# The last layer norm of a two-layer cross-attention kernel: normalising on ScalarE with a scale and a bias, instead of on VectorE

### What does this kernel compute?

```python
def _L1_xattn_ref(q, k, v, Wq, bq, Wk, bk, Wv, bv, Wo, bo, ln_g, ln_b):
    ...
    attn = jax.nn.softmax(scores, axis=-1)
    out = jnp.einsum('bhqk,bkhd->bqhd', attn, v_).reshape(b, lq, V_DIM)
    out = out @ Wo + bo
    resid = q[..., :V_DIM] if V_DIM < Q_DIM else q
    x = resid + out
    mu = jnp.mean(x, axis=-1, keepdims=True)
    var = jnp.mean(jnp.square(x - mu), axis=-1, keepdims=True)
    return (x - mu) / jnp.sqrt(var + LN_EPS) * ln_g + ln_b
x = _L0_xattn_ref(x, ctx_1024, ...)
x = _L1_xattn_ref(x, ctx_1024, ctx_1024, ...)
```

### Which lines change?

In the last stage the two `yhat` instructions of a unit go from VectorE, where they were a subtraction and a multiplication by two columns, to ScalarE, as activations with the scale `rstd` and a bias. VectorE makes that bias, `centre` = -mean x rstd, in one instruction on 112x2 elements at the place in its step where it normalised before. ScalarE's two activations stand in its step i behind the read of `aoT` for unit i + 1. A semaphore `centre_done` is added between them, and `centre` is a new pair of tiles.

```diff
+    centre = two("centre", [PT, UP])
...
-    def normalise(dve, i, u):
+    def centres(dve, i, u):
         dve.wait_ge(*done("rs", i))
         if i >= 2:
-            dve.wait_ge(*done("gained", i - 2))
+            dve.wait_ge(*done("xh", i - 2, UP))
+        nc.vector.scalar_tensor_tensor(out=centre[u][:, :], in0=mv[u][:, :, 0], scalar=-1.0, in1=rstd[u][:, :],
+                                       op0=ALU.mult, op1=ALU.mult).then_inc(m["centre_done"], 1)
+
+    def normalise(act, i, u):
+        act.wait_ge(*done("centre_done", i))
+        if i >= 2:
+            act.wait_ge(*done("gained", i - 2))
         for p in range(UP):
-            nc.vector.tensor_scalar(yhat[u][:, p, :], y[u][:, p, :], mv[u][:, p, 0:1], rstd[u][:, p:p + 1],
-                                    ALU.subtract, ALU.mult).then_inc(m["xh"], 1)
+            nc.scalar.activation(yhat[u][:, p, :], y[u][:, p, :], ACT.Identity, bias=centre[u][:, p:p + 1],
+                                 scale=rstd[u][:, p:p + 1]).then_inc(m["xh"], 1)
...
         if layer == 0 and has(-1):
             high_queries(act, i - 1, 1 - u)
+        elif layer == 1 and has(0):
+            normalise(act, i, u)
...
         elif layer == 1 and has(0):
-            normalise(dve, i, u)
+            centres(dve, i, u)
```

More of the change, by code:

```diff
@@ L1443, in after_cross @@
     names = ["turned", "rden_done", "ao_done", "ao_tr", "aoT_done", "proj", "y_done", "y_kept",
-             "y_tr", "yT_done", "qp", "q_store", "q_hi", "q_low", "st", "ag", "ve_done", "rs",
+             "y_tr", "yT_done", "qp", "q_store", "q_hi", "q_low", "st", "ag", "ve_done", "rs", "centre_done",
              "xh", "gained", "offset", "stored0", "stored1", "gates"]
```

### Where does the old version spend its time?

One profiled execution on the slowest core, in us unless ns is written; L12 is line 12 of the kernel. 1 busy time (PEld: TensorE's weight loads), 2 busy tenths in 40 slices (PEclk: granted clock), 3 DMA queues, 4 the chain that ended last, 5 costly groups with the idle time before them and its releaser, 6 DMA issues. The chain is left out here.

```text
span 1832.4 us, 56969 instructions
## 1 busy us (share of the span) xinstructions
PE 1684.8 (92%) x20868; PEld 1353.2 (74%) x20868; DVE 1324.7 (72%) x3011; ACT 1135.2 (62%) x1485; POOL 628.4 (34%) x577
## 2 busy tenths in 40 slices
PE   4688779999999999999998689999999999999994
PEld 4544447878888888888887468888888888888874
DVE  3566477878888888888874567777777777777746
ACT  1255555666666666666664556666666666666651
POOL 1377554545555555555540211111111111111103
PEclk9899989999999999999999889999999999999987
DMA  3000045565555555555652366666666666666620
GB/s 92 1 1 0 1 107 131 135 131 137 138 138 139 138 138 138 139 138 140 139 109 50 91 138 141 139 138 138 138 138 140 138 139 138 138 138 141 130 54 21
DMA packets 92241, 206.97 MB, mean 113 GB/s; under 512 B 53532, under 2 KB 59452, under 8 KB 92156
## 3 DMA queue, kind: packets, MB, share of 16 engines
q1 hardware_dynamic: 90188, 204.85, 50.4%
q10 hardware_dynamic: 1968, 0.96, 0.2%
HBM read 51.83 MB, written 0.92 MB: 29 GB/s over the span
## 5 line engine op out<-in xcount | busy, mean ns | idle before, releaser
L987 DVE TENSOR_REDUCE c_part_max<-ps 128x1 f32<-128x500 f32 x1344 | 827.9, 670 | 239.4 <-PE ps L1100 230.0
L1020 ACT ACTIVATE c_probs<-ps 125x896 f32<-125x896 f32 x768 | 700.8, 917 | 222.4 <-PE ps L1124 141.0
L1124 PEld LDWEIGHTS ps<-c_q_op,c_k_op 103*125 103x125 f32 x3072 | 430.3, 190 | 154.6 <-issue 66.3
L1124 PE MATMUL ps<-c_q_op,c_k_op 103*125 103x224 f32 x3072 | 482.3, 287 | 28.5 <-issue 12.8
L1100 PE MATMUL ps<-c_k_hi,c_q_blk 128*128 128x500 f32 x1344 | 502.6, 444 | 5.0 <-DVE c_k_lo L978 2.8
L936 POOL TENSOR_TENSOR c_q_op<-c_q_parts,quad_mask 96x224 fp32r<-96x224 f32 x256 | 135.3, 558 | 892.7 <-DMA c_q_parts<-oT_all 703.2
L1140 PE MATMUL ps<-c_probs,c_v_op 125*32 125x168 f32 (+1 forms) x12288 | 327.0, 263 | 0.0
L1140 PEld LDWEIGHTS ps<-c_probs,c_v_op 125*32 125x32 f32 x12288 | 286.4, 111 | 44.0 <-ACT c_probs L1020 14.8
L1100 PEld LDWEIGHTS ps<-c_k_hi,c_q_blk 128*128 128x128 f32 x1344 | 225.9, 190 | 79.3 <-DVE c_part_max L987 52.6
L1081 PE MATMUL ps<-c_ctxT,wk 128*128 128x500 f32 x384 | 199.2, 604 | 0.5 <-ACT c_ctxT L1027 0.5
L1112 PE MATMUL ps<-wv,c_ctxT 128*125 128x128 f32 x1536 | 193.5, 276 | 0.0
(11 more groups left out here) (139 smaller groups left out, 1354.2 us busy)
## 6 DMA issues: line engine op xcount, KB each, us to landing
c_k_op<-c_k_hi SPq DMA_DIRECT2D x512, 187.5 KB, 5.4
c_raw<-in_ctx_dram SPq DMA_DIRECT2D x64, 750.0 KB
c_k_op<-c_k_lo SPq DMA_DIRECT2D x256, 187.5 KB, 5.4
c_q_parts<-q_hi SPq DMA_DIRECT2D x512, 7.0 KB, 4.1
c_q_parts<-oT_all SPq DMA_DIRECT2D x256, 7.0 KB, 2.9
x_all<-in_x_dram SPq DMA_DIRECT2D x1, 896.0 KB, 6.3
out_dram<-p_yb SPq DMA_DIRECT2D x8, 112.0 KB, 1.8
w<-in_L_xattn_ff_w_dram ACTq DMA_DIRECT2D x1, 256.0 KB, 6.7
```

The lines of the kernel that those rows point to most:

```text
L987: nc.vector.tensor_reduce(part_max[:, i // 3, i % 3:i % 3 + 1], ps[:, 4 + i % 3, 0:JB], AX.X, ALU.max).then_inc(m["max_done"], 1)
L1020: nc.scalar.activation(probs[(NT * u + n) % NB][:, :].rearrange("p (a n) -> p a n", a=2), ps[0:JP, 2 * k:2 * k + 2, 0:2 * GT], ACT.Exp).th ...
L1124: mm = nc.tensor.matmul(ps[0:JP, 2 * k + g // 2, GT * (g % 2):GT * (g % 2) + GT], k_op[u][:, g, JP * n:JP * n + JP], q_op[u][:, g, :, :].r ...
```

### How fast was the old version?

| what | value |
|---|---|
| median of 3 executions | 1834.23 us (1829.28 to 1836.32) |
| profiled execution, its own time | 1834.17 us |
| span of the profiled execution | 1832.4 us |
| busy over the span: PE, DVE, ACT, POOL | 92%, 72%, 62%, 34% |
| start of `rstd` of the first and of the last unit in the last stage | 1799.58 and 1825.57 us |
| end of the last unit's `yb` | 1829.45 us |

### Did it help?

The edit hardly moved the run time (-0.42%).

On the chip of the first comparison the kernel after takes 1824.14 us (1818.12 to 1828.42, 17 runs), and the kernel before 1831.75 us (1827.47 to 1839.45, 17 runs). The ratio is 0.9958, with a 95% interval of 0.9946 to 0.997. That is 7.7 us less, between 5.5 and 9.9. A later comparison on another chip gave 0.9971 (0.9956 to 0.9986), 5.3 us less, between 2.6 and 8.0.

The account below looks back on a forecast made before the run. In the last stage VectorE and GpSimd hold each other; without the yhat pair VectorE needs about 2.75 us a unit, GpSimd about 2.2. Units of 2.7 to 3.1 us instead of 3.81 return 5 to 7.5 us: 1828.5 us, range 1823.5 to 1833.5.

Parts of the forecast that it names:

- forecast of 2.7 to 3.1 us a unit: Last stage, steady part: a unit takes 2.7 to 3.1 us instead of 3.81, upper end if GpSimd holds up the bias.
- the bias, put at 0.17 us: Last stage, VectorE: the one small added instruction on 112x2 takes 0.17 us, as ve does.
- The 2.75 us that VectorE was given for a unit: Last stage: VectorE's remaining 2.58 us a unit with the new small instruction makes about 2.75 us.
- its other 2.58 us: Last stage: what is left on VectorE in a unit once the yhat pair is gone, 2.58 us.
- at most 0.45 us for each new activation: Last stage, ScalarE: at most 0.45 us for the aoT read, twice that for two new activations, 1.35 us in all.
- The fear that the hand-over from VectorE to ScalarE to GpSimd: Last stage: hand-over or queued activations stretch a unit to about 4.1 us, some 2 us more, 1836 us; slower 0.03.
- the end of the last unit gains nothing: End of the last stage: the last unit still ends with two products and the store, and gains nothing more.
- 5 to 7.5 us were forecast for the stage: Last stage: shorter units over seven intervals, the first already short, give 5 to 7.5 us back.
- inside half a per cent: Whole kernel: the gain can hardly pass half a per cent, 9.2 us, except by scatter; chance within it 0.79.

### Why was the prediction right, and where its terms were off?

The main cause: in the last stage VectorE's two normalising instructions, with their input in SBUF, did not end before GpSimd had finished both products of the previous unit. That made VectorE and GpSimd take turns, 3.81 us a unit. With the normalisation on ScalarE, VectorE waits only for the first product, with one tiny instruction (the bias, -mean x `rstd`), and a unit takes 2.95 us. The stage lost 5.63 us of 29.87. Two runs show that it was this pair on VectorE: with the pair left in as useless work and ScalarE normalising all the same, a unit took 3.87 us and the time was that of before (ratio 1.0005, 0.9989 to 1.002); with the pair kept as in before but its input `y` moved to PSUM, it took 0.72 us instead of 1.30 and a unit 3.24 us, with nothing moved to another engine. A third run shows what was left: with means and variances in PSUM in the kernel after, the bias took 0.15 us instead of 0.43 and a unit 2.67 us.

The parts of the 0.87 us that a unit lost follow from these runs:

| step | a unit | difference | what it is |
|---|---|---|---|
| before | 3.81 us | | pair on VectorE, held by GpSimd |
| pair kept, `y` in PSUM | 3.24 us | -0.57 us | the hold-up of the pair |
| bias on VectorE, means in PSUM, pair on ScalarE | 2.67 us | -0.57 us | the pair's work (0.72 us) less the bias (0.15 us) |
| after | 2.94 us | +0.27 us | the hold-up of the bias |

So by these runs the hold-up was worth as much as the work. (Where it read SBUF with GpSimd idle the pair took 0.59 us, less than the 0.72 us from PSUM. By that measure 0.71 of its 1.30 us were hold-up, so the table puts the hold-up too low and the work too high.)

- The forecast of 2.7 to 3.1 us a unit, with the upper end for a bias that GpSimd holds up, held at 2.94 to 2.95 us. The term that was off is the bias, put at 0.17 us: free of GpSimd it takes 0.15 us, but here it took 0.43 us in the steady units and 0.68 us in the last two. The 2.75 us that VectorE was given for a unit added the 0.17 us in full to its other 2.58 us. In the trace the next instruction starts before the bias has ended: 0.07 us behind its start where it was not held up, which made 2.67 us a unit, and 0.36 us behind it where it was, which made 2.95.
- ScalarE was given at most 0.45 us for each new activation, from its larger read out of PSUM, so 0.90 us for two. One took 0.49 us, but two in a row 0.88 us, as they overlap: the size of one was slightly low, that of the pair right. ScalarE had time to spare, as it still waits 1.73 us for the bias in each steady unit.
- The fear that the hand-over from VectorE to ScalarE to GpSimd, or activations queued ahead of the reads of `aoT`, would lengthen a unit to about 4.1 us didn't come true. With the bias not held up, the same chain through three engines ran at 2.67 us a unit.
- That the end of the last unit gains nothing held: 3.91 us from the last `rstd` to the last `yb`, 3.88 us before.
- 5 to 7.5 us were forecast for the stage, and it gave 5.63. The time came out at 1824.14 us against 1828.5 forecast, inside 1823.5 to 1833.5, and 0.42% below before, inside half a per cent. The forecast lay 5.7 us under the 1834.23 us that before had taken in three runs, about the 5.63 us that the stage gave. Of the 4.4 us between forecast and result, 2.5 are the kernel before, whose median over seventeen runs was 1831.75 us; the other 1.9 are the difference between 7.6 us of the medians and those 5.7 us, and the interval of the measured gain, 5.5 to 9.9 us, is wider than that. So that the time came to lie inside the range by 0.6 us says little about the mechanism; the length of the stage says more. With only the new tiles and semaphore added, unused, no change of the time showed (ratio 1.0002, 0.9984 to 1.002).

The Trainium skill has a rule that bears on both hold-ups, on the page "SBUF — State Buffer", section "Who interferes with whom": GpSimd's ports to SBUF are VectorE's second pair, held for a whole instruction. An instruction of VectorE with two SBUF inputs contends with one of GpSimd that reads SBUF, and an instruction in a mode that uses both ports contends with GpSimd too; one with at most one SBUF input and outside such a mode does not. The traces agree for the bias: with two SBUF inputs it took 0.43 us and with one of them in PSUM 0.15 us. They fit for the pair, 1.30 us from SBUF and 0.72 us from PSUM, but that it ran in such a mode from SBUF is inferred, as no trace shows the mode.

### What carries over to other kernels?

Where VectorE and GpSimd work side by side, look at whether a VectorE instruction ends together with a GpSimd one again and again, and compare its shortest duration with its median: a wait for GpSimd is hidden in busy time. If it lies in a loop, moving one operand to PSUM can end the wait without moving any work to another engine (here 3.7 us of the stage, where moving the pair to ScalarE gave 5.6), and even an instruction on two elements can hold the loop. For a change in a stage of 30 us within 1830, judge by that stage's own length in the trace: it repeated within 0.05 us from profile to profile, while the start of the last copy ahead of it scattered by 12 us.

### What did the runs show of the hardware that was not expected?

- A tiny VectorE instruction is held up too: the bias, on 112x2 elements, took 0.15 us free and up to 0.68 us beside a product of 0.72 us on GpSimd.
- It seems to go both ways. With the old pair left in as useless work behind the bias, `yb` on GpSimd took 0.77 to 0.79 us in seven units and 0.72 us in the last, when VectorE was done. VectorE's first instruction of the pair was issued ahead of `yb` there and took 0.33 us, as little as when free, at the gap of 0.08 us between GpSimd's two products; that GpSimd was the one that waited is read from these lengths.
- A VectorE product with one operand in PSUM ran beside GpSimd at its usual pace: the division of the sums (`ao`, 112x96) took 0.26 us both during `yg` and without it.
